# Changing over two halves of a tile by transfers inside SBUF instead of by a second set of products

### Which function is being tuned?

```python
x_norm = _layernorm(x, ln1_g, ln1_b)
beta = x_norm @ w_in.T                          # 2*64 columns
beta_r, beta_i = jnp.split(beta, 2, axis=-1)    # real and imaginary halves
c_r, c_i = _chunked_eigenstate(log_decay, frequency, beta_r, beta_i)
# inside: a scan of (decay * exp(i*frequency)) within chunks of C = 64 rows
...
h = jnp.concatenate([c_r, c_i], axis=-1) @ w_out.T
gate = jax.nn.sigmoid(x_norm @ w_gate.T + b_gate)
x1 = residual + gate * h
```

### Which lines change?

The second set of products, its weights and its bank go. VectorE copies beta from its bank to SBUF (`bs`, in float32) in a step of its own; SyncE then has two DMA transfers of 64 partitions by 2 KB each write the halves, changed over, to `bx`; VectorE's recurrence step reads `bs` and `bx`. The copy stands where the recurrence step stood, and the recurrence step stands two places later, behind gate * h of block 2. In group 0 the copy stands ahead of the tables.

```diff
@@ class Places
         bank(("beta", 0), "dve")
-        bank(("beta2", 0), "dve")
...
                         bank(("beta", g + 1), "dve")
-                        bank(("beta2", g + 1), "dve")
@@ class Sync
+    def change(self, g):
+        k, e = self.k, self.e
+        if g:
+            e.wait_ge(k.eg, 2 * g)
+        k.emptied(e, ("beta", g))
+        e.dma_start(out=k.bx[0:64, :], in_=k.bs[64:128, :]).then_inc(k.bxL, 16)
+        e.dma_start(out=k.bx[64:128, :], in_=k.bs[0:64, :]).then_inc(k.bxL, 16)
...
         for q in range(4, 16):
             self.load_xa(q)
+        self.change(0)
         for g in range(GA, GB):
...
             for b in range(4):
                 self.store_a(g, b)
+                if b == 1 and g + 1 < GB:
+                    self.change(g + 1)
@@ class Tensor
     def beta(self, g):
         k, e = self.k, self.e
         x = k.xnT(g)
-        for nm, w in (("beta", k.w_in), ("beta2", k.w_in2)):
-            key = (nm, g)
-            k.free(e, key)
-            if nm == "beta":
-                k.emptied(e, ("t", g, 3))
-            for c in range(8):
-                ins = e.matmul(k.bank(key)[:, :], w[:, c, :], x[:, c, :], start=(c == 0), stop=(c == 7))
-            ins.then_inc(k.pg, 1)
+        key = ("beta", g)
+        k.free(e, key)
+        k.emptied(e, ("t", g, 3))
+        for c in range(8):
+            ins = e.matmul(k.bank(key)[:, :], k.w_in[:, c, :], x[:, c, :], start=(c == 0), stop=(c == 7))
+        ins.then_inc(k.pg, 1)
@@ class Vector, eig
-        pa, pb = k.bank(("beta", g)), k.bank(("beta2", g))
-        k.full(e, ("beta", g))
-        own.mark(e.tensor_copy(k.bend[:, 8 * g + 1:8 * g + 9], pa[:, CH - 1::CH]))
-        e.tensor_mul(v3(k.eu[:, :]), v3(pa[:, :]), tab(k.tc)).then_inc(k.rv, 1)
-        k.full(e, ("beta2", g))
-        e.tensor_mul(v3(k.ew[:, :]), v3(pb[:, :]), tab(k.ts)).then_inc(k.rv, 1)
+        own.wait()
+        own.mark(e.tensor_copy(k.bend[:, 8 * g + 1:8 * g + 9], k.bs[:, CH - 1::CH]))
+        own.mark(e.tensor_mul(v3(k.eu[:, :]), v3(k.bs[:, :]), tab(k.tc)))
+        e.wait_ge(k.bxL, 32 * (g + 1))
+        own.mark(e.tensor_mul(v3(k.ew[:, :]), v3(k.bx[:, :]), tab(k.ts)))
...
+    def beta(self, g):
+        k, e, own = self.k, self.e, self.own
+        key = ("beta", g)
+        k.full(e, key)
+        own.wait()
+        if g:
+            e.wait_ge(k.bxL, 32 * g)
+        e.tensor_copy(k.bs[:, :], k.bank(key)[:, :]).then_inc(k.rv, 1)
+        e.wait_ge(k.rv, k.P.count[k.P.n[key]])
@@ class Vector, run_a
         self.pre(0)
         self.split_bias()
+        self.beta(0)
         self.tables()
         self.eig(0)
         self.pre(1)
...
                 self.gp(g, 1)
                 self.st(n, 3)
                 self.zn(n, 2)
-                self.eig(g + 1)
+                self.beta(g + 1)
                 self.zn(n, 3)
                 self.gp(g, 2)
+                self.eig(g + 1)
                 self.gp(g, 3)
@@ class Pool, run_a
         self.load(k.w_in[:, :, :], d["w_in"][:, :, :], k.wA)
-        self.load(k.w_in2[:, :, :], d["w_in2"][:, :, :], k.wA)
```

More of the change, by code:

```diff
@@ L156, in __init__ @@
                           ("bgate", [1, D]), ("bmlp2", [1, D]), ("fb2", [1, D]), ("coup", [128, 256]),
-                          ("w_in", [128, 8, 128]), ("w_in2", [128, 8, 128]), ("w_outT", [128, D]),
+                          ("w_in", [128, 8, 128]), ("w_outT", [128, D]),
                           ("w_gate", [128, 8, D]), ("w1", [128, 32, 8, 128]), ("w2", [128, 32, D]),
@@ L180, in memory @@
         self.w_in = slots("w_in", [128, 8, 128], 56)
-        self.w_in2 = slots("w_in2", [128, 8, 128], 57)
+        self.bs = slots("bs", [128, TT], 61, F32)
+        self.bx = slots("bx", [128, TT], 62, F32)
         self.woutA = slots("woutA", [128, D], 58)
@@ L312, in semaphores @@
         self.wA, self.wG = sem("wA"), ring("wG", 2)
+        self.bxL = sem("beta_turned")
         self.xeL = ring("xeL", 4)
@@ L638, in run_a @@
         self.turn(0)
-        e.wait_ge(k.wA, 32)
+        e.wait_ge(k.wA, 16)
         self.beta(0)
@@ L1042, in eig @@
             own.mark(e.tensor_mul(k.bend[:, 8:9], k.bend[:, 8:9], k.flag[:, 0:1]))
-        k.emptied(e, ("beta2", g))
+        own.wait()
         own.mark(e.tensor_add(k.eu[:, :], k.eu[:, :], k.ew[:, :]))
@@ L1936 @@
         w_in=stage_s(w_in)[:, 0],
-        w_in2=stage_s(np.concatenate([w_in[64:128], w_in[0:64]], axis=0))[:, 0],
         w_outT=np.ascontiguousarray(np.asarray(ins["L0_attn_w_out"]).T),
```

### Where does the old version spend its time?

The page is one execution under the profiler, slowest core; times in us unless marked ns, Lnnn a source line. Parts: engine busy times, 40 slices in busy tenths (PEclk is TensorE's granted clock), DMA queues, the critical chain, the costliest instruction groups (busy, mean ns, idle before and its releaser), DMA issues.

```text
span 3329.2 us, 44610 instructions; the slowest of 8 cores (3319.7 to 3329.2 us)
## 1 busy us (share of the span) xinstructions
PE 3172.0 (95%) x15297; PEld 1475.0 (44%) x15600; DVE 1560.7 (47%) x2735; ACT 1109.9 (33%) x1606; POOL 433.3 (13%) x451
## 2 busy tenths in 40 slices
PE   5999999999999999999999999999988999999997
PEld 2444444444444444444444444444444444444443
DVE  7773322322232222343343333343267777776776
ACT  3554122212221231121121121121345655636655
POOL 3554111111110111000000000000000000001111
PEclk9999999999999999999999999999999999999998
DMA  6878412311221157621121021021722122263443
GB/s 168 192 190 176 126 58 76 102 62 63 79 102 57 64 133 159 120 77 61 36 83 61 36 82 61 29 89 51 139 89 76 64 95 87 85 158 133 158 153 127
DMA packets 89793, 329.29 MB, mean 99 GB/s; under 512 B 9955, under 2 KB 10339, under 8 KB 86502
## 3 DMA queue, kind: packets, MB, share of 16 engines
q1 hardware_dynamic: 55878, 193.63, 17.5%
q0 software_dynamic: 8640, 51.91, 10.1%
q10 hardware_dynamic: 25056, 80.89, 6.1%
HBM read 278.68 MB, written 99.61 MB: 114 GB/s over the span
## 4 chain that ended last, share of the span: by engine, by line
PE 83%; DVE 7%; issue 4%; DMA 3%; ACT 2%; POOL 1%; DVEq 0%; ACTq 0%; POOLq 0%; SPq 0%
PE p L721 22%; PE p L705 15%; PE p L692 13%; PE p L733 11%; PE p L772 3%; PE p L783 3%; PE p L662 3%; PE p L757 3%; PE p L750 3%; PE p L807 2%; PE p L834 2%; PE p L609 2%; DMA xin<-x_t 1%; DVE ssq L1225 1%; PE p L819 1%
## 5 line engine op out<-in xcount | busy, mean ns | idle before, releaser
L721 PE MATMUL p<-xnT,cw 128*128 128x512 bf16 x3384 | 745.6, 380 | 8.5 <-DVE hc L1127 4.8
L721 PEld LDWEIGHTS p<-xnT,cw 128*128 128x128 bf16 x3456 | 338.4, 98 | 414.3 <-issue 8.0
L692 PE MATMUL p<-xnT,w_sb 128*128 128x512 bf16 x2256 | 495.7, 379 | 2.5
L705 PE MATMUL p<-w_sb,h 128*128 128x512 bf16 x2256 | 495.7, 379 | 2.5
L1451 ACT ACTIVATE res<-res,qnm 128x1024 f32<-128x1024 f32 x136 | 155.8, 1146 | 757.6 <-DVE res L952 757.6
L733 PE MATMUL p<-wd_sb,hc 128*128 128x512 bf16 x1692 | 371.1, 379 | 1.9
L1127 DVE SCALAR_TENSOR_TENSOR hc<-p,sg 128x512 bf16<-128x512 f32 x216 | 149.2, 692 | 468.9 <-PE p L721 468.5
L692 PEld LDWEIGHTS p<-xnT,w_sb 128*128 128x128 bf16 x2304 | 225.4, 98 | 271.8
L705 PEld LDWEIGHTS p<-w_sb,h 128*128 128x128 bf16 x2304 | 225.1, 98 | 269.7
L1534 ACT ACTIVATE sg<-p 128x512 f32<-128x512 f32 x216 | 129.0, 597 | 600.7 <-PE p L721 590.6
L1520 ACT ACTIVATE h<-p,cols_sb 128x512 bf16<-128x512 f32 x288 | 197.8, 687 | 325.3 <-PE p L692 321.3
(11 more groups left out here) (183 smaller groups left out, 3174.0 us busy)
## 6 DMA issues: line engine op xcount, KB each, us to landing
s_t<-res ACTq DMA_DIRECT2D x104, 512.0 KB, 2.7
res<-s_t SPq DMA_DIRECT2D x100, 512.0 KB, 3.9
xin<-s_t SPq DMA_DIRECT2D x54, 512.0 KB, 5.3
res<-xs SPq DMA_DIRECT2D x40, 512.0 KB, 6.3
x1r<-x_t SPq DMA_DIRECT2D x36, 512.0 KB, 7.6
w_sb<-w POOLq DMA_DIRECT2D x32, 512.0 KB, 13.0
xin<-x_t SPq DMA_DIRECT2D x32, 512.0 KB, 7.1
out<-res ACTq DMA_DIRECT2D x32, 512.0 KB, 2.8
```

Of the source, the lines that this page charges most:

```text
L692: ins = e.matmul(k.bank(key)[:, :], k.w1[:, i, c, :], x[:, c, :], start=(c == 0), stop=(c == 7))
L705: ins = e.matmul(ps[:, TT * h:TT * h + TT], hh, k.w2[:, c, TT * h:TT * h + TT], start=(c == 0), stop=(c == 31))
L721: ins = e.matmul(k.bank(key)[:, :], k.cw[:, s, c, :], x[:, c, :], start=(c == 0), stop=(c == 7))
```

### How fast was the old version?

| | |
|---|---|
| median of 3 runs | 3328.61 us (3328.38 to 3328.92) |
| the profiled execution's own time | 3331.03 us |
| span of the profiled core (the slowest) | 3329.2 us |
| cores | 3319.7 to 3329.2 us |
| PE busy | 3172.0 us (95%) |
| DVE busy | 1560.7 us (47%) |
| ACT busy | 1109.9 us (33%) |
| POOL busy | 433.3 us (13%) |

### What was expected?

TensorE was taken to set the pace in the gate stage. 13.8 + 1.4 - 4.5 - 3.5 gave about 7 us less, with 1 us taken off for waits at the stage's end: 3322.5 us, range 3313 to 3332.

### What happened to the run time?

New time over old: 1.011, so slower.

| | before | after |
|---|---|---|
| undisturbed runs | 3328.3 to 3328.9 us | 3359.6 to 3376.8 us |
| ratio after / before | | 1.011, 95% interval 1.0095 to 1.0126 |
| the profiled execution's own time | 3331.03 us | 3376.81 us |
| span of the profiled core | 3329.2 us | 3375.3 us |
| first MLP product, all cores | 285.3 to 289.0 us | 315.3 to 322.8 us |

The kernel became 1.1% slower: the ratio of 1.011 is about 36 us of 3328.6.

The account below looks back on a forecast made before the run.

Parts of the forecast that it names:

- the strongest way to the other side: Gate stage: transfers land 8 us or more after the copy, VectorE sets a pace over 28 us, about 3338 us; slower 0.15.
- the landing time: Each group's two transfers: 4.6 us as a 512 KB store, stall 1 to 2 us mostly hidden, cost about 0.5 us.
- The slack of VectorE: Each gate-stage group: VectorE's work rises from 22.4 of 27.3 us to 23.4 of 25.6, leaving 2.2 us for waiting on transfers.
- The saving on TensorE: Gate stage: half of 16 beta products removed, about 1.7 us a group, 13.8 us over eight groups; beta 1 about 1.4 more.
- Seven groups: Groups in the gate stage's middle: about 1.7 us saved on TensorE in each, about 0.5 us lost to transfer stalls.
- Start: Before beta 1: VectorE must wait for beta 0 before building the tables, so beta 1 starts 4 to 5 us later.
- End: End of the gate stage: 1 us taken off the gain for waits where the DMA engines are full.

### Why was the prediction wrong?

The prediction was 3322.5 us, 6 us faster; measured was a ratio of 1.011, about 36 us slower, outside the range of 3313 to 3332 us. It had named the mechanism that won (transfers that land 8 us or more after the copy, VectorE sets the pace) as the strongest way to the other side, but gave slower a chance of 0.15 and the mechanism 3338 us. Its pace of over 28 us a group was near (29.6 us measured); the time was not, as more than half of the loss lies at the start and the end of the stage.

**Main cause.** VectorE runs its list in order and stands in the recurrence step until the changed-over halves have landed: 47.6 us in seven waits on the profiled core, 36 to 53 us by core over the kernel. With the transfers and their waits left out the kernel took 3324.3 to 3329.8 us, the time of before (ratio 0.9995, interval 0.9983 to 1.0008); with the transfers running but unread it took the same (0.9995, 0.9979 to 1.0011) though they landed as late. So the wait is the loss against before, not the bytes and not the new order alone.

**The term that failed: the landing time.** It was taken as the 4.6 us of a 512 KB store, a stall of 1 to 2 us and 0.5 us in each of seven groups. Measured: a median of 7.6 to 9.1 us by core, 10.0 to 10.7 us for the pair of transfers issued at 135.6 us, and stalls of 6.8 us on average and up to 8.5 us. The store's median was the wrong row for it: it is a median over the stage, while this pair is issued when others have just been put on (two stores of 512 KB from 129.7 us on and a weight load at 134.0 us). It was also the shortest of the three large groups in the same view of the kernel before, from 60 to 250 us:

```profile
xa<-xs SPq DMA_DIRECT2D x16, 512.0 KB, 12.4
w_sb<-w POOLq DMA_DIRECT2D x13, 512.0 KB, 10.0
```

Loads of rows and of weights, of the same 512 KB, took 12.4 and 10.0 us there. The DMA engines are 90 to 99% busy until the pair lands and 3% after. Moving one weight load (512 KB as it lands, on another queue) away from it cut the landing to 6.0 to 7.0 us and the kernel to 3348.5 to 3354.4 us, with most of that gain in the seven groups; ScalarE's queue instead of SyncE's gave 7.4 to 7.9 us and 3351.6 to 3356.3 us, with most of that gain at the start. Both gain, neither is enough. The Trainium skill, DMA: Bandwidth & Descriptors, section "Issuing engines are not separate DMA queues", says that DMAs run on the same 16 engines whoever starts them; the trace agrees, with a median of 7.4 to 7.9 us on ScalarE's queue against 7.6 to 9.1 us on SyncE's. The same page, section "Anatomy of one DMA — SWDGE (gpsimd) path", puts the fixed part of a DMA that GpSimd issues at about 2.0 us; the quickest pair here, issued by SyncE at 79.0 us, landed in 2.2 to 2.3 us. The DMA engines were 65% busy then (78 to 80 us). So the low figure needs room on the engines, and around most of the later pairs there was none.

**The slack of VectorE was added up rightly, and the cost of missing it was not followed.** 22.4 us of work before, 23.4 after, and about 7 us of waiting make 30.4 us; the starts of beta 1 to beta 8 lie 26.1 to 31.9 us apart, 29.6 us on average. TensorE then pays in two places: 3.1 us for the copy, which frees the bank that the second half of block 3 needs, and up to 3.1 us for the recurrence. Behind the wait for the copy it also runs slower: the 16 products from 135.90 us on take 5.30 us instead of 3.62, at a granted clock of 0.58 from 136 to 140 us, most of the time at the lower of its two levels (1.2 GHz). That TensorE was not the limit any more shows in two cores whose granted clock over the first 320 us was 0.80 instead of 0.93: they started the MLP at 319.8 and 322.8 us, no more than 2 us behind the profiled one (320.8).

**The saving on TensorE was right in the middle and given back at both ends.** Starts of beta 1, beta 8 and the MLP in TensorE's timeline, in us, of one core each:

| kernel | beta 1 | seven groups | beta 8 to MLP | MLP starts |
|---|---|---|---|---|
| before | 60.62 | 192.84 | 35.34 | 288.80 |
| changed | 71.61 | 207.09 | 42.08 | 320.78 |
| without the transfers | 66.34 | 182.06 | 39.99 | 288.39 |
| the same, tables ahead of the copy of beta 0 | 61.53 | 182.26 | 38.40 | 282.19 |

- Seven groups: 1.7 us less in each was forecast, 0.5 of it lost again. Without the transfers it is (192.84 - 182.06) / 7 = 1.54 us less, so the saving was sized rightly; with them it is 2.04 us more.
- Start: 4 to 5 us later was forecast. Without the transfers beta 1 is 5.7 us later, and with the tables put first again 0.9 us: that step held for the copy. But the changed kernel is 11.0 us later, since the first pair of transfers is issued behind twelve loads of rows, lands after up to 15.6 us on that core, and VectorE waits 5.0 us for it. The prediction had no term for that.
- End: about 1 us was taken off for full DMA engines. The loss is another one and larger. From beta 8 to the MLP 1.7 us should have been won; it is 4.7 us longer even without the transfers, and 6.7 us with them. The recurrence was moved behind gate * h of block 2, and VectorE evicts the MLP's turned tile behind it: TensorE waits 4.45 us (6.87 with the transfers) where it waited 0.76 and 0.53 us, and its next 16 products then take 6.14 us instead of 3.6, at a granted clock of 0.59. This is read from the timeline; the old order was not tried at the end alone.

So the sum of the 32 us on the profiled cores: 11.0 at the start, 14.2 in the seven groups, 6.7 at the end; as means of all eight cores 11.6, 11.9 and 8.1. The middle has less than half of it. Without the transfers its 10.8 us of gain and the 10.4 us lost at the ends cancel, which is why taking the wait away leads back to the time before and hardly below it.

### What carries over to other kernels?

Price a transfer inside SBUF by what else the DMA engines have to move at the moment it is issued, not by its bytes or by a median over the stage, and put as much work between issue and use as the worst landing wants. When a wait is put into an in-order engine, add its whole length to that engine's list and see what stands behind it: here seven waits of 6.8 us on average stopped products and evictions that had nothing to do with the transfers. And a change that is repeated in each group has a first and a last group of its own, which can eat the gain of all those between.

### What was not expected of the hardware?

- Transfers of 128 KB from partition to partition took 2.2 us at the least and 7.6 to 9.1 us as a median, no less than stores of 512 KB in the same stretch (7.0 us as a median).
- The same transfers on ScalarE's queue, where nothing else stood, landed in 7.4 to 7.9 us as a median; the longest landing fell more, from 15 to 17.5 us to 9 to 10 us. Here the queue made the worst case, and the full engines the usual one.
- Stores of rows landed in 7.0 us as a median instead of 4.6. That goes with the transfers on the same queue: on the profiled cores it was 4.4 us without the transfers, 6.1 us with the transfers on SyncE's queue but unread, and 4.3 us with them on ScalarE's queue.
- The multiplication with the sine table took 2.84 us instead of 0.69 in two of nine groups of the kernel without the transfers. It now reads SBUF twice, where one side came from a bank before (0.68 us in all groups). Why those two were slow was not tried; GpSimd adds beside it in a fast group too.
